# The eighth adapter's product inside the first C stage, and a second F stage of four whole tiles

## What was changed

The eighth adapter's product (both chunks) is taken into C0, between the main matmuls of its second tile and that tile's closing matmul, and the turning of the eighth y into the third tile in the same way. F1 then waits once for all of y and runs four whole tiles of 512 columns. ScalarE's and VectorE's lists are reordered to match: the eighth y and the first chunk of worg come ahead of the fourth C tile.

```diff
@@ ScalarE
             split_c(0, 0)
             split_weight("w0", 7, 1)
             split_y(6)
-            for m in range(1, KT):
-                split_c(0, m)
+            split_c(0, 1)
+            copy_y(7)
+            split_c(0, 2)
+            split_y(7)
+            split_weight("worg", 0, 0)
+            split_c(0, 3)
             split_lora_a(1)
-            copy_y(7)
-            split_weight("worg", 0, 0)
-            split_y(7)
             split_weight("worg", 0, 1)
@@ TensorE
-            def stage_f1(meanwhile):
-
-                pe.wait_ge(y_lo, HB + HB // 2)
-                for m in range(KT - 1):
-                    take_bank(group_no["F", 1, m])
-                    f_tile(1, 0, m, range(KT))
-                    if m == 0:
-                        meanwhile()
+            def stage_f1():
+
                 pe.wait_ge(y_lo, B)
-                for m in range(KT - 1):
-                    f_tile(1, 1, m, range(KT)).then_inc(group_done, 1)
-                dense(group_no["F", 1, KT - 1], "wd", KT - 1, y_pair).then_inc(group_done, 1)
+                for m in range(KT):
+                    dense(group_no["F", 1, m], "wd", m, y_pair).then_inc(group_done, 1)
@@
-            def stage_c(h, meanwhile=None):
+            def stage_c(h, between={}):
                 for m in range(KT):
                     g = group_no["C", h, m]
                     dense(g, "w1", m, x1_pair, closes=False)
-                    if m == 0 and meanwhile:
-                        meanwhile()
+                    if m in between:
+                        between[m]()
@@
+            def last_adapter():
+                stage_a(B - 1, 0)
+                stage_a(B - 1, 1)
@@
             stage_l(0)
-            stage_c(0, lambda: turn_y(B - 2))
-            stage_a(B - 1, 0)
-            stage_a(B - 1, 1)
-            stage_f1(lambda: turn_y(B - 1))
+            stage_c(0, {0: lambda: turn_y(B - 2), 1: last_adapter, 2: lambda: turn_y(B - 1)})
+            stage_f1()
             stage_g(0)
```

## The program it belongs to

```python
# layer 0
c = einsum('bsi,boi->bso', x, L0_cond_weight[adapter_ids])      # one 512x512 adapter per batch
x = x + einsum('bsi,oi->bso', c, dequant(L0_ffn_weight)) + L0_ffn_bias
# layer 1
base = einsum('bsi,oi->bso', x, L1_cond_weight) + L1_cond_bias
c = base + 0.5 * einsum('bsr,or->bso', einsum('bsi,bir->bsr', x, lora_A[labels]), lora_B)
coeffs = softmax((c.mean(axis=1) @ Wq.T) @ lora_keys.T / sqrt(128))      # over 8 experts
h = einsum('bsi,eir->bser', c, lora_down)
x = x + einsum('bsi,oi->bso', c, W_org) + einsum('be,bser,ero->bso', coeffs, h, lora_up)
```

## Where the time went without the edit

| | before |
|---|---|
| median of 3 runs | 162.86 us (162.01 to 163.42) |
| the profiled execution's own time | 162.98 us |
| its span in the profile | 161.3 us |
| TensorE matmul busy (PE) | 152.5 us, 95% of the span |
| TensorE weight load busy (PEld) | 126.2 us, 78% |
| VectorE busy (DVE) | 77.0 us, 48% |
| ScalarE busy (ACT) | 58.2 us, 36% |
| share of PE in the chain that ended last | 92% |
| VectorE's low part of y, mean of 8 | 686 ns |
| PE from 50.20 to 76.90 us | busy 26.70 us of 26.70, granted clock 1.00 |

### Profiler output for the unedited kernel

One profiled execution on the slowest core, in us unless ns is written; L12 is line 12 of the kernel. 1 busy time (PEld: TensorE's weight loads), 2 busy tenths in 40 slices (PEclk: granted clock), 3 DMA queues, 4 the chain that ended last, 5 costly groups with the idle time before them and its releaser, 6 DMA issues.

```text
span 161.3 us, 2101 instructions
## 1 busy us (share of the span) xinstructions
PE 152.5 (95%) x780; PEld 126.2 (78%) x780; DVE 77.0 (48%) x137; ACT 58.2 (36%) x111; POOL 8.5 (5%) x24
## 2 busy tenths in 40 slices
PE   7349999999999999999999999999999999999993
PEld 7324459879988888998888888878888888889892
DVE  0000388959999796656690246425525413000231
ACT  3000359669687933712650531107343200000000
POOL 2000000216123000000000000000000000000000
PEclk9956999999999999999999999999999999999999
DMA  2299999999985500000000000000000024200224
GB/s 68 58 330 356 415 404 405 407 393 397 284 302 145 217 0 0 4 0 0 0 0 0 4 0 0 0 0 0 4 0 0 0 74 121 65 4 0 65 65 130
DMA packets 10074, 19.03 MB, mean 118 GB/s; under 512 B 1360, under 2 KB 5456, under 8 KB 10064
## 3 DMA queue, kind: packets, MB, share of 16 engines
q1 hardware_dynamic: 8992, 17.57, 30.8%
q0 software_dynamic: 496, 1.05, 2.0%
q10 hardware_dynamic: 576, 0.27, 0.6%
HBM read 16.79 MB, written 2.10 MB: 117 GB/s over the span
## 4 chain that ended last, share of the span: by engine, by line
PE 92%; SPq 3%; DMA 2%; issue 1%; DVE 0%
PE bank L678 26%; PE bank L679 26%; PE bank L680 26%; PE bank L706 8%; SPq L244 3%; DMA staged<-w 2%; PE bank L794 2%; PE bank L724 2%; PE bank L810 1%; PE bank L849 0%; PE bank L862 0%; DVE x L598 0%; PE bank L855 0%; SPq L255 0%
## 5 line engine op out<-in xcount | busy, mean ns | idle before, releaser
L678 PE MATMUL bank<-y_hi,wd_hi 128*128 128x256 f32 (+1 forms) x60 | 17.9, 298 | 0.0
L598 DVE TENSOR_TENSOR x<-bank,x 128x512 f32<-128x512 f32 (+1 forms) x9 | 5.7, 632 | 25.4 <-PE bank L680 25.4
L706 PE MATMUL bank<-staged,x 128*128 128x512 f32 x24 | 13.1, 698 | 4.7 <-DMA staged<-w 4.7
L679 PE MATMUL bank<-y_lo,wd_hi 128*128 128x256 f32 (+1 forms) x60 | 17.4, 290 | 0.0
L680 PE MATMUL bank<-y_hi,wd_lo 128*128 128x256 f32 (+1 forms) x60 | 17.4, 290 | 0.0
L469 DVE TENSOR_TENSOR y_lo<-bank,y_hi 128x512 fp32r<-128x512 f32 x8 | 5.5, 686 | 18.7 <-ACT y_hi L336 18.7
L706 PEld LDWEIGHTS bank<-staged,x 128*128 128x128 f32 x24 | 5.2, 228 | 10.6 <-issue 10.6
L679 PE MATMUL bank<-x1s_lo,w_hi 128*128 128x512 f32 x32 | 12.5, 390 | 0.0
L678 PE MATMUL bank<-x1s_hi,w_hi 128*128 128x512 f32 x32 | 12.5, 390 | 0.0
L680 PE MATMUL bank<-x1s_hi,w_lo 128*128 128x512 f32 x32 | 12.5, 389 | 0.0
L678 PEld LDWEIGHTS bank<-y_hi,wd_hi 128*128 128x128 f32 x60 | 11.4, 190 | 1.1 <-DVE y_lo L469 1.0
(11 more groups left out here) (116 smaller groups left out, 349.4 us busy)
## 6 DMA issues: line engine op xcount, KB each, us to landing
staged<-w SPq DMA_DIRECT2D x18, 512.0 KB, 8.2
x<-xT SPq DMA_DIRECT2D x7, 256.0 KB, 7.4
out<-x SPq DMA_DIRECT2D x7, 256.0 KB, 2.6
staged<-wd SPq DMA_DIRECT2D x2, 512.0 KB, 9.9
staged<-worg SPq DMA_DIRECT2D x2, 512.0 KB, 7.2
staged<-down SPq DMA_DIRECT2D x2, 512.0 KB, 7.0
staged<-up SPq DMA_DIRECT2D x2, 512.0 KB, 4.6
lora_a_sb<-lora_a POOLq DMA_DIRECT2D x8, 64.0 KB, 4.9
```

The lines of the kernel that those rows point to most:

```text
L598: nc.vector.tensor_tensor(x1_tile, by_batch(bank[at][:, :])[:, b0:b1, :], x1_tile, ALU.add)\
L678: nc.tensor.matmul(acc, s_hi, m_hi, start=first, stop=False)
L679: nc.tensor.matmul(acc, s_hi, m_lo, start=False, stop=False)
L706: last = nc.tensor.matmul(y_bank[b % 2][:, :], x1[:, b, k, :], staged[n % STAGES][:, kk * FEAT:(kk + 1) * FEAT], start=k == 0, stop=k == K ...
```

## Expected

The prediction took TensorE to bound the kernel where the change acts, through its matmuls' width and any new wait. It summed -0.44 + 0.85 + 0.2 = +0.6 us, or 163.4 us from 162.86, with a range of 162.3 to 164.4.

## Measured

New time over old: 1.0077, so slower.

| | before | after |
|---|---|---|
| median, 5 runs each | 162.86 us (162.01 to 163.42) | 164.32 us (163.97 to 164.69) |
| ratio to before | | 1.0077, 95% interval 1.0046 to 1.0108 |
| span of the profiled execution | 161.3 us | 162.3 us |
| C0's second tile to G0 on TensorE | 23.38 us | 24.27 us |
| G0's first matmul to the end of the span | 84.4 us | 84.4 us |

The kernel is slower by 0.77% by the ratio, about 1.25 us on 162.86; the two medians lie 1.46 us apart. The fourth row of the table is the measure used from here on, the distance from the first matmul of C0's second tile to the first of G0: 76.91 - 53.53 us before, 77.88 - 53.61 us after. This distance holds everything that the change touches on TensorE, and it does not depend on when the stretch begins. The fifth row is the span less G0's start, 161.3 - 76.91 and 162.3 - 77.88 us.

What follows compares the result with a forecast made beforehand.

Steps and rivals of the forecast that it cites:

- The saving by wide matmuls in the second F stage: Second F stage on TensorE: 36 matmuls of 512 columns replace 72 of 256, saving 8.62 - 8.18 = 0.44 us.
- The wait for the eighth adapter's second half: Eighth product on TensorE: second half wanted at 57.62, VectorE's low part ends at 58.36; costs 0.74 us, about 0.85 with restart.
- The wait in front of the second F stage: Start of the second F stage: it needs all of y, whose low part ends late; another 0.1 to 0.3 us.
- The sum: Whole kernel: -0.44 + 0.85 + 0.2 = +0.6 us, giving 163.4 us from 162.86.
- Everything else on TensorE: TensorE's work besides the narrow matmuls taken away: only moved, with no size given.
- the later stages as having slack: Later stages: worg, down and up splits finish well before their use; no size given.
- The strongest way to the other side: Eighth product's second half arrives in time, VectorE passing the first C tile earlier; only narrow matmuls go, 162.4 us.

## Review

### Why the prediction was right in direction and too low in size

The kernel became slower because VectorE works its list in order, and in that list two results that TensorE now needed sooner stood behind work on C tiles that nobody needed yet. The first is the low part of the second half of the eighth adapter's weights, which ended at 58.44 us where TensorE wanted it at 57.70. The second is the low part of the eighth batch's y, which ended at 66.79 us where the second F stage wanted it at 66.63. TensorE was packed before the change: from the second tile of the first C stage to the first matmul of the stage that multiplies by worg it took 23.38 us, all of it busy. After the change this distance was 24.27 us, 0.89 us more, and from there to the end of the span both kernels take 84.4 us. With VectorE's two orders turned round in the changed kernel, and nothing else, the distance fell to 22.91 us and the time to 162.44 us beside 163.20 us for 35 runs of the kernel before, a ratio of 0.9967 (0.9938 to 0.9996), where the change itself has 1.0077 (1.0046 to 1.0108).

- **The saving by wide matmuls in the second F stage was forecast as 0.44 us.** It is there: with the waits removed, running the same tiles in 72 matmuls of 256 columns and not in 36 of 512 lengthened the distance from 22.91 to 23.41 us, 0.50 us. The listed durations (283 and 390 ns) would say 72 x 0.283 - 36 x 0.390 = 6.3 us; the distances between starts (0.120 and 0.227 us, at a granted clock of 1.00) are what counts. By the Trainium skill, "TensorE: Matmul & The Clock Gate", section "Wait — 56ns, not 53.3ns?", a warm matmul costs its columns at 2.4 GHz and about 2.5 ns, which for 36 pairs would save only 0.09 us (an estimate). The runs here show 0.50 us, over five times that, and the measurement decides.
- **The wait for the eighth adapter's second half was forecast as 0.85 us, 0.74 of it the lateness of its low part and the rest an estimated restart, the time until TensorE's matmuls follow one another as usual.** The place, the cause and the lateness (58.44 - 57.70 us) were right. The size was a little low: the distances between starts show 0.96 us, and the kernel in which only VectorE's order for this chunk was turned round had a distance of 23.27 us, 1.00 us less. The error lies in the restart, for which no row was read: from the end of the low part at 58.44 us to the next matmul at 58.58, and 0.08 us more on the matmul behind it, 0.22 us where 0.11 was estimated.
- **The wait in front of the second F stage was forecast as 0.2 us.** The forecast set the end of the low part of the eighth y, 3.36 us after the start of the third C tile's closing matmul, against the time at which TensorE is through, 3.2 to 3.3 us, and gave 0.1 to 0.3 us. It was 0.32 us, from starts of 66.40, 66.85 and 67.18 us. Turning round VectorE's order for the eighth y alone shortened the distance by 0.35 us. The bare lateness, 66.79 against 66.63 us or 0.16 us, is the upper end of what the forecast's own times give; the restart, 0.06 us to the next matmul and 0.10 us on the one behind it, doubled it.
- **The sum was forecast as +0.6 us, and the time as 163.4 us; the kernel took 164.32 us.** By the experiments the terms are -0.50 + 1.01 + 0.36 = +0.87 us: with only one of the two orders turned round the distance was 23.92 us (the first wait left) or 23.27 us (the second wait left), which is 1.01 or 0.36 us above the 22.91 us with both. So about 0.3 us of the 0.65 us by which the ratio lies above the forecast (1.25 against 0.6 us) is the two undersized waits, less the slightly larger saving. The other 0.4 us or so shows in no stretch of the traces; it is within the ratio's interval, 0.75 to 1.76 us. The five runs of the kernel before may account for it: their median, 162.86 us, is 0.34 us below that of the 35 later runs. The changed kernel's five runs have mean granted clocks of 0.977 to 0.979, and the 23 of the 35 with clocks in that range have a median of 163.49 us, 0.83 us below 164.32. That fits the 0.89 us of the distance, but these runs were not taken together with the changed kernel's, so it is not shown.
- **Everything else on TensorE was forecast as only moved, and the later stages as having slack.** Both held: with both orders turned round the distance is 22.91 us, where 23.38 - 0.44 = 22.94 us follows from the saving alone, and from the first matmul of the stage that multiplies by worg to the end of the span it is 84.4 to 84.5 us in all six traces.
- **The strongest way to the other side was that the second half of the eighth product comes in time, with 162.4 us.** It did not in the kernel as changed. Making only that happen, with VectorE's order for this chunk turned round, gave a ratio of 0.9991 (0.9963 to 1.0020) and a distance 0.11 us below the 23.38 us of the kernel before: the 162.4 us, 0.997 of the kernel before, had left out the wait in front of the second F stage, which stayed. Only with both orders turned round was the ratio 0.9967.

That VectorE keeps its order shows plainly: the chunk's high part was ready at 56.07 us, and VectorE still began the sum over the C tile at 56.36 and the mean at 57.08 before it turned to the chunk at 57.22. The Trainium skill, "TensorE: Matmul & The Clock Gate", section "Architectural detail: the array is 16× 32×32, not 1× 128×128", calls VectorE a strict FIFO; the trace agrees.

### What to carry to other kernels

When work is moved forward on a packed engine, each thing that it waits for has to be moved forward on the engines that make it, and the rows give the test: the time at which it is now wanted against the end of its maker, plus the restart, 0.22 and 0.16 us on the two waits here. Look at what stands in front of the maker's job and whether anyone needs that yet, a bank that it sets free included; here the exchange of neighbours in VectorE's list was worth 1.0 and 0.35 us. Cost matmuls by the distance between starts, and compare kernels that differ by half a per cent over the stretch that the change touches as well as by their times.

### What was not expected of the hardware

The time at which the first C stage is reached differs from execution to execution by more than the whole effect: its second tile's first matmul starts at 52.78 us with both orders turned round, and at 54.26 us when the second F stage is narrow as well, though the two kernels are the same up to there. The difference arises in the first adapters' products. The chain has their first twelve matmuls in one piece (start us, us, what); in the kernel with both orders turned round:

```profile
10.26 6.81 PE bank L708 x12
```

and with the narrow second F stage as well:

```profile
10.16 8.38 PE bank L708 x12
```

Windows of the first kernel (the third figure from the end is the granted clock, ahead of the DMA share and GB/s):

```profile
10.00:12.00 2.00, 1.74 (x2) 0.84 (x3) 0.00 (x0) 0.00 (x0) 0.00 (x0) 0.50 0.98 344
12.00:14.00 2.00, 2.00 (x5) 0.90 (x4) 0.00 (x0) 0.00 (x0) 0.00 (x0) 0.72 0.90 283
14.00:16.00 2.00, 2.00 (x6) 0.85 (x5) 0.00 (x0) 0.60 (x1) 0.00 (x0) 1.00 1.03 413
```

and of the second:

```profile
12.00:14.00 2.00, 2.00 (x4) 0.96 (x3) 0.00 (x0) 0.00 (x0) 0.00 (x0) 0.50 0.93 289
14.00:16.00 2.00, 2.00 (x3) 0.72 (x3) 0.00 (x0) 0.00 (x0) 0.00 (x0) 0.50 1.03 412
16.00:18.00 2.00, 2.00 (x6) 0.81 (x5) 0.00 (x0) 0.60 (x1) 0.00 (x0) 0.95 1.03 422
```

TensorE had idled for 4.0 us after its warm-up matmuls (from 1.20 us, for 5.06 us, in the first of the two), waiting for the first weights, and begins its real work at a granted clock of 0.50, the level of 1.2 GHz. In one execution the clock rises to 2.4 GHz between 12 and 14 us, in the other only between 16 and 18 us, and the twelve matmuls take 1.57 us longer. That is close to the 1.80 us between the fastest and the slowest of the 35 runs of the kernel before. Of these, 22 have a mean granted clock of 0.979 and a median of 163.50 us, and seven have 0.988 or 0.989 and none above 162.64 us. The five with 0.998 to 1.000 took 162.71 to 163.01 us, so the clock is not the whole of the scatter, and what else makes it is not shown. The Trainium skill, "TensorE: Matmul & The Clock Gate", section "What's actually happening", says that the number of matmuls at the low clock varies from run to run of one kernel. The traces agree, as far as two kernels that are the same up to there can show it: 6.81 us for the twelve matmuls in one and 8.38 us in the other.
